# First expert layer: the turns of the second and third group of sorted rows move two pieces of work ahead

## What was changed

In the list of pieces the turn of the second group goes from behind the down product of the third tile to in front of the up product of the fourth one, and the turn of the third group likewise in front of the up product of the eighth tile. The first group's turn stays at the head. As positions go by place in the list, the pieces up and down that are passed come one place later on every engine.

```diff
 def ffn_pieces():
 
-    out = []
+    out = [("turn", 0)]
     for j in range(NJ):
-        if j % 4 == 0:
-            out.append(("turn", j // 4))
         out.append(("up", j))
         if j:
             out.append(("down", j - 1))
+        if j % 4 == 2 and j // 4 + 1 < NG:
+            out.append(("turn", j // 4 + 1))
         if j and j % 4 == 0:
             out.append(("out", j // 4 - 1))
     return out + [("down", NJ - 1), ("out", NG - 1)]
```

## The computation

```python
h = _L0_tok_ref(x, L0_tok_W, L0_tok_b)                      # convolution of 5 taps, relu: 8 x 746 x 128
h = h + _L0_attn_ref(_layernorm(h, axis=-1), L0_attn_W_v, L0_attn_W_theta)
h = h + _L0_ffn_ref(_layernorm(h, axis=-1), L0_ffn_w_gating, L0_ffn_gamma, L0_ffn_w1, L0_ffn_w2)
...
# inside _L0_ffn_ref: each row goes to the expert of its largest gate (capacity permitting)
xn = _layernorm(expert_in, gamma)
hidden = jax.nn.gelu(jnp.einsum('ebcd,edh->ebch', xn, w1), approximate=False)
expert_out = jnp.einsum('ebch,ehd->ebcd', hidden, w2)
out = jnp.einsum('ebcd,bnec->bnd', expert_out, combine)
...
h = h + _L1_attn_ref(...)                                   # two softmax maps of 8 heads
h = h + _L1_ffn_ref(...)                                    # 16 experts
```

## The kernel as it stood

| | before |
|---|---|
| median of three runs | 2121.01 us (2119.11 to 2122.97) |
| profiled execution, its own time | 2114.15 us |
| its span | 2112.3 us |
| mean granted TensorE clock | 0.935 |
| TensorE busy | 1613.9 us (76%) |
| VectorE busy | 1729.3 us (82%) |
| ScalarE busy | 1603.0 us (76%) |
| GpSimd busy | 1007.7 us (48%) |

### One profiled run, no edit

One profiled execution on the slowest core, in us unless ns is written; L12 is line 12 of the kernel. 1 busy time (PEld: TensorE's weight loads), 2 busy tenths in 40 slices (PEclk: granted clock), 3 DMA queues, 4 the chain that ended last, 5 costly groups with the idle time before them and its releaser, 6 DMA issues. The chain is left out here.

```text
span 2112.3 us, 44248 instructions
## 1 busy us (share of the span) xinstructions
PE 1613.9 (76%) x10741; PEld 838.2 (40%) x10741; DVE 1729.3 (82%) x3290; ACT 1603.0 (76%) x3135; POOL 1007.7 (48%) x1973
## 2 busy tenths in 40 slices
PE   5688888866778878788787887878878788766653
PEld 5677777754322222222222222222222222345542
DVE  4346666646999999999999999999999999776650
ACT  2244444444899999999999999999999999844431
POOL 1233333332245555555555555555555555546443
PEclk7799999988799999999999999999999999977776
DMA  3666666564101111111111111111101110035554
GB/s 90 186 173 196 199 196 195 175 205 148 58 29 31 29 29 30 32 30 29 29 30 31 31 29 29 30 32 30 29 29 30 31 31 29 12 112 140 160 163 124
DMA packets 216434, 170.02 MB, mean 80 GB/s; under 512 B 33547, under 2 KB 197491, under 8 KB 216371
## 3 DMA queue, kind: packets, MB, share of 16 engines
q1 hardware_dynamic: 205459, 141.69, 23.4%
q0 software_dynamic: 7168, 12.24, 2.1%
q10 hardware_dynamic: 3744, 15.34, 1.9%
HBM read 117.95 MB, written 51.19 MB: 80 GB/s over the span
## 5 line engine op out<-in xcount | busy, mean ns | idle before, releaser
L1932 DVE TENSOR_REDUCE stat<-ps 128x1 f32<-128x746 f32 x768 | 720.6, 938 | 1.8 <-PE ps L1033 1.7
L1046 PE MATMUL ps<-parts 99*128 99x373 bf16 x1476 | 370.5, 333 | 134.6 <-ACT x_t L1362 58.6
L1033 PE MATMUL ps<-parts 96*128 96x373 bf16 x1476 | 368.9, 332 | 111.9 <-ACT x L1353 56.3
L1066 PE MATMUL ps<-x_t,v_head 128*17 128x373 f32 (+1 forms) x1536 | 312.9, 486 | 0.0
L1362 ACT ACTIVATE x_t<-ps 128x746 f32<-128x746 f32 x384 | 306.9, 799 | 2.5 <-PE ps L1046 1.6
L1033 PEld LDWEIGHTS ps<-parts 96*128 96x128 bf16 x1476 | 101.9, 109 | 428.7 <-ACT xin L1353 113.2
L1046 PEld LDWEIGHTS ps<-parts 99*128 99x128 bf16 x1476 | 102.3, 108 | 366.3 <-ACT x_t L1362 156.7
L1645 POOL CAST mp<-stat 128x6 bf16<-128x6 f32 x128 | 24.0, 188 | 454.6 <-DVE stat L1932 454.6
L1938 DVE TENSOR_REDUCE stat<-xin 128x1 f32<-128x746 f32 x192 | 179.2, 933 | 0.0
L1938 DVE TENSOR_REDUCE stat<-x_t 128x1 f32<-128x746 f32 x192 | 179.2, 933 | 0.0
L1672 POOL TENSOR_TENSOR stat<-stat,plus_half 128x6 f32<-128x6 f32 x128 | 170.7, 1334 | 14.8 <-POOL mp L1655 6.9
(11 more groups left out here) (305 smaller groups left out, 3307.8 us busy)
## 6 DMA issues: line engine op xcount, KB each, us to landing
arena<-in_L_ffn_w SPq DMA_DIRECT2D x176, 256.0 KB, 3.5
parts<-parts_dram SPq DMA_DIRECT2D x246, 72.0 KB
parts_dram<-parts ACTq DMA_DIRECT2D x26, 576.0 KB, 3.8
parts<-parts_dram SPq DMA_DIRECT2D x246, 48.0 KB
ys_dram<-v_all SPq DMA_DIRECT2D x40, 256.0 KB, 2.6
max_dram<-mp_t SPq DMA_DIRECT2D x512, 1.1 KB
v_all<-xs_dram SPq DMA_DIRECT2D x8, 832.0 KB, 6.7
parts<-parts_dram SPq DMA_DIRECT2D x246, 24.0 KB
```

What stands on the lines that cost most here:

```text
L1033: last = nc.tensor.matmul(ps[0:m, 2 * (t % 2) + r, 0:W], q_of(g, slot)[0:SK, c0:c0 + m], k_of(g, slot)[0:SK, r * PITCH:r * PITCH + W], sta ...
L1046: last = nc.tensor.matmul(ps[0:m, 4 + r, 0:W], k_of(g, slot)[0:STACK, c0:c0 + m], q_of(g, slot)[0:STACK, r * PITCH:r * PITCH + W], start=T ...
L1066: last = nc.tensor.matmul(ps[c:c + VD, bank, 0:W], v_head[slot // 2][0:m, k, :], e_ring[n_slot(slot, k)][0:m, r, 0:W], start=(kt == 0), st ...
L1932: nc.vector.tensor_reduce(stat[slot][:, 0, t:t + 1], ps[:, 2 * (t % 2):2 * (t % 2) + 2, 0:W], XY_AXES, ALU.max, negate=True).then_inc(s["n ...
```

## On the chip

The edit hardly moved the run time (-0.31%).

| | before | after |
|---|---|---|
| median, kernels side by side | 2120.81 us (2118.61 to 2122.97, 11 runs) | 2114.72 us (2109.01 to 2121.81, 11 runs) |
| ratio | | 0.9969, 95% interval 0.9956 to 0.9981 |
| profiled execution, its own time | 2114.15 us | 2109.01 us |
| its span | 2112.3 us | 2107.2 us |

The kernel is faster by 0.31%; the medians differ by 6.1 us, and the interval allows 4.0 to 9.3 us (0.0019 and 0.0044 of 2121 us). The profiled execution of the kernel before is not one of the eleven.

The account below looks back on a forecast made before the run. In the first stage's middle iterations TensorE, in program order, was taken as nearly always busy, the others waiting on it. Savings of 5 us plus 0 to 2 us, counted as 6 us, gave 2115 us, range 2109.5 to 2120.5.

Parts of the forecast that it names:

- The second group's turn: Before the fifth tile: removing TensorE's 1.00 us wait only lengthens the transpose's following wait for xr by what is saved.
- The third group's turn: Before the ninth tile: TensorE's 0.86 us wait is on the path; removing it saves 0.8 to 0.9 us per full iteration.
- The sum: First stage: 5 us for six full iterations, 0 to 2 us for first and last batch, 6 us in all.
- The way to a slower kernel: Seventh tile's down product slides back, expert load starts some 2 us later; if late, about 2130 us; slower 0.06.

## Afterwards

### Why the prediction was right, and where its reason was off

The prediction was 2115 us, from 2109.5 to 2120.5 us, and more likely faster by over 0.2% than not. Measured were 2114.72 us and 0.31% less than before.

**The main cause of the gain.** It is the third group's turn alone. With only that one moved the kernel took 2113.17 us against 2118.87 us of the kernel before (ratio 0.9971, 0.9955 to 0.9988), as much as with both (0.9969). Each middle iteration of the first stage is 0.84 us shorter between the transpose of x and the second query product. 0.69 us of that lies between the two query products and comes with ScalarE's order: it no longer has the copy of the turned group between the first query product and that product's two copies, the second of which releases the next product. That order by itself would have brought an estimated 0.25 us of it; the rest needed TensorE's own wait gone as well, as told below. The other 0.15 us is TensorE's: a down product no longer stands ahead of the first query product.

**The second group's turn is worth nothing: right.** The prediction read that the wait of 1.00 us before the fifth tile lies ahead of a wait for VectorE's xr, and that this one would grow by what is saved. With only the second group's turn moved the wait for xr rose from 3.4 to 9.3 us in a stretch of 340 us, and the kernel took 2119.86 us against 2118.87 us (ratio 0.9998, 0.9982 to 1.0014). What TensorE saves ahead of such a wait, it loses in it.

**The third group's turn, 0.8 to 0.9 us per iteration: right in size, off in its reason.** The step was: behind TensorE's wait of 0.86 us before the ninth tile's up product TensorE runs without a gap to the convolution, so that wait is on the path and its removal pays. ScalarE's earlier copies were named beside it, as something that also happens. But there was a gap: the weight load of the second query product, right behind that up product, waited 0.27 us for ScalarE's `split_rest`, and that copy set the pace. With that wait filled on TensorE by a down product, and ScalarE's order left alone, the stretch of each middle iteration from one batch's gate product (L933, of the expert layer) to the next batch's first gram product (L912, of the attention) fell by 0.04 to 0.13 us of the 0.84, and the kernel took 2117.44 us against 2118.87 us. With the change in place but a down product put ahead of the first query product again, TensorE waited 0.79 to 0.80 us for ScalarE in each iteration, and in four of five that stretch was 0.4 to 0.5 us shorter than before all the same; in the fifth the clock fell. (The kernel took 2120.99 us against 2123.32 us of the kernel before, ratio 0.9987, 0.9963 to 1.0010.) In the kernel before, the last thing ahead of the second query product was ScalarE's copy: split_rest ended at 272.06 and the product began at 272.11 us. TensorE, by an estimate from rows of its timeline, would have been free at 271.86 us: the up product ran from 270.90 us, and the same product behind the second turn, begun at 256.16, was followed by the next work at 257.12 us, 0.96 us later. So TensorE's wait lay inside a longer one, and both had to move: ScalarE's copies by themselves could have brought 0.25 us by this estimate, which no run tried; TensorE's wait by itself brought nothing between the two products (3.96 us with it filled, 3.93 us before). That 0.86 and 0.84 lie so close is chance as far as the runs show: the change happened to relieve both.

The page "PSUM — Partial Sum Buffer" of the Trainium skill, section "Engine vs sequencer instructions", says that ScalarE's queue is strictly first in, first out. The trace agrees: before, `parts` (270.56 us) came only after the turned group's copy (270.08 us), though TensorE had started its product ahead of that group's turn (268.18 against 269.55 us).

The page "Perfetto Trace Analysis" of the Trainium skill, section "Optimization Strategies", advises to work on the engine that blocks the critical path when TensorE idles on others. This case agrees: TensorE's idle time named the right engine, ScalarE, and the gain came with that engine's order; only filling the idle time gained 0.12 us per iteration.

**The sum: right.** Expected were 5 us for six full iterations and 0 to 2 us for the first and last batch. In the profiled executions five middle iterations gave 0.84 us each, 4.2 us. In the iteration behind them, the stretch from the transpose to the second query product took 7.35 us before and 6.55 us after, 0.80 us; in the last one 6.39 and 5.48 us, 0.91 us. The first iteration with an expert layer, which has no query products yet, gave nothing: its stretch from the gate product to the next gram product went from 26.56 to 26.77 us. Together 5.7 us, against 6.1 us between the medians. (The profiled pair's difference of 5.1 us holds 1.8 us that lay ahead of the first gram product, at 26.38 and 24.57 us, where nothing was changed, and less from the rest; the sums by stretch are the better witness.)

**The way to a slower kernel did not come about.** The prediction feared that the expert load behind the delayed down product would come too late for the eleventh tile. It did start later, 5.87 us behind the transpose of x instead of 3.55 us. In the kernel after:

```profile
269.24 0.34 SPq L661 DMA_DIRECT2D arena<-in_L_ffn_w  x1
...
269.68 0.38 SPq L662 DMA_DIRECT2D arena<-in_L_ffn_w  x1
...
275.16 1.05 PE L966 MATMUL ps<-arena 128*128 128x128 f32 x8
```

The load is issued at 269.24 and 269.68 us, and the product that reads it starts at 275.16 us with no wait before it; 5.5 us were enough.

### What to carry to other kernels

When an engine waits for a copy, ask which queue's order made the copy late and what else that order delays: here the wait on TensorE was 0.86 us, but what paid was that ScalarE's next two copies could start 0.7 us sooner after their product. A wait that is followed, before the next hand-over to another engine, by a second wait for something independent is worth nothing; one line of the timeline further on shows it. Where two engines reach a hand-over close together, here within some 0.2 us of each other, moving the later limit alone gains no more than that distance, and moving the earlier one alone gains nothing; for more, both have to go in one change.

### What the runs showed of the hardware

One stretch of an iteration repeats far better than the kernel's time: from the gate product to the next gram product four iterations of one execution agreed within 0.02 us, while executions of the same kernel before ran from 2112.44 to 2126.77 us on one chip. A difference of 0.1 us per iteration could be read there from one profile, where 13 executions against 29 gave the whole time an interval of plus or minus 3 us. The rest of the iteration, from the gram to the gate product, does not repeat so well (21.3 to 22.9 us before).

Part of what differs is TensorE's clock. In the run of the change with a down product put back ahead of the first query product two stretches are out of line, one from gate to gram of 33.77 us (about 31.8 elsewhere) and the one from gram to gate behind it of 26.2 us (about 23 around it). The windows of that kernel show it; the columns are the stretch, its length, TensorE's busy time and instructions, the granted clock as a share of full speed, the DMA share and GB/s:

```profile
203.76 0.88 PE L853 MATMUL ps<-ident,xr 128*128 128x128 f32 x6 [2.78 <-DVE xr L1769]
```

```profile
204.00:212.00 8.00, 8.00 (x45) 0.57 0.30 94
...
220.00:226.00 6.00, 6.00 (x47) 1.00 0.50 169
```

```profile
249.00:253.00 4.00, 3.94 (x21) 0.57 0.85 283
253.00:262.00 9.00, 7.94 (x72) 1.00 0.49 138
262.00:267.00 5.00, 4.20 (x24) 0.66 0.91 226
```

```profile
264.03 1.92 PE L966 MATMUL ps<-arena 128*128 128x128 f32 x8
```

In three short stretches the clock was at its lower level (1.2 of 2.4 GHz) for most of the time, and the up product of one tile took 1.92 us in the last of them instead of 1.06 us. The first of them came behind a wait of 2.78 us for xr, the second behind a wait of 1.74 us for an expert's weights, the third behind a wait of 1.86 us for xr. The kernel after has a wait of 1.86 us for xr too (at 256.68 us), and behind it the up product took 1.06 us, so such a wait alone does not bring the clock down. In the profiled executions of the three kernels with the second group's turn moved, such a fall behind the wait for xr came in 3 of 15 middle iterations: two in this one, and one with only that turn moved, which made its stretch 35.09 us long. In the three with that turn where it was (waits of 0.57 to 1.30 us) it came in none of 15. That is too few to say that the longer waits bring the falls, and it was not tested further.

Another fall stands in every middle iteration of the kernel before too, around the first gram product, ahead of which TensorE waits 3.8 us or more for x. The mean granted clock from gram to gate was 0.91, 0.89, 0.89, 0.93 and 0.93 there, so by an estimate from these TensorE was at the lower level for 3 to 5 us of each.
